# A graph network on one core: the work between its first and second pass over the edges, in one pipeline instead of three stages

## The diff under test

`nodes_0`, `table_1` and `keep_nodes` are gone. The nodes are loaded by SP in `first_pass`, into `x0`, which that pass doesn't use otherwise. A new block `first_nodes` does the rest in seven parts of 14 blocks (two halves of 7, each with its own PSUM banks), written out without a loop: the nodes of a part are normalized by themselves, and its table is made while the next part goes through the node stage. The copies into `cat` and out of the table's PSUM are on ACT now; the cut-off and the addition of the nodes are one instruction; each part is stored to `x_d` and `t1_d` when it is done. The extract leaves out the three removed functions and the allocation of tiles and semaphores.

```diff
-def nodes_0(nc, m, x, Wt, b):
...
+        s_clear, s_nodes = m.sem("nodes_cleared"), m.sem("nodes_in")
...
             for b in range(2):
                 sp.dma_start(ea[:, b], ea_v[:, b * CH:(b + 1) * CH, :]).then_inc(s_ea[b], 16)
+            sp.wait_ge(s_clear, 1)
+            load_nodes(sp, m.x, table, s_nodes)
...
             sp.wait_ge(s_kept, 48)
+            sp.wait_ge(s_nodes, 32)
...
+            dve.memset(m.x[:, WINS - 1, :], 0.0).then_inc(s_clear, 1)
             dve.memset(m.acc[:], 0.0).then_inc(s_ones, 1)
...
-def table_1(nc, m):
...
+def first_nodes(nc, m, Wt, b):
...
+    BK = 2 * BLK
+    BLOCKS = WINS // BK
...
+        cat, catT, xT = sb("cat", [P, 2, BK, 2 * D]), sb("catT", [2 * D, 2, BLK, P]), sb("xT", [D, 2, BLK, P])
+        h, sq, tab = sb("h", [P, BK, D]), sb("sq", [P, BK, D]), sb("tab", [P, WINS, W])
+        mean, var, rstd = [sb(n, [P, BK]) for n in ("mean", "var", "rstd")]
...
+        @block.sync
+        def _(sp):
+            sp.dma_start(w_sb[:], Wt).then_inc(s_in, 16)
+            sp.dma_start(b_sb[:], b.unsqueeze(0).broadcast_to([P, D])).then_inc(s_in, 16)
+            t1 = m.t1_d.rearrange("(j p) w -> p j w", p=P)
+            for p in range(BLOCKS):
+                sp.wait_ge(s_dve, (p + 1) * PER)
+                sp.dma_start(m.x_d[:, part(p), :], m.x[:, part(p), :]).then_inc(s_out, 16)
+                sp.wait_ge(s_tab, 2 * (p + 1))
+                sp.dma_start(t1[:, part(p), :], tab[:, part(p), 0:ROW1]).then_inc(s_out, 16)
+            sp.wait_ge(s_out, 32 * BLOCKS)
+        @block.vector
+        def _(dve):
+            pre, link = Link(dve, s_pre), Link(dve, s_dve)
+            pre(dve.tensor_scalar(inv[:], m.acc[:, :, D:D + 1].rearrange("p j o -> p (j o)"), 1.0, None, ALU.max))
+            pre(dve.reciprocal(inv[:], inv[:]))
+            def mean_of_edges(p):
+                if p >= 2:
+                    dve.wait_ge(s_turned, 2 * (p - 1))
+                return dve.tensor_tensor(cat[:, p % 2, :, D:2 * D], m.acc[:, part(p), 0:D], bc(inv[:, part(p)], 2, D), ALU.mult)
+            pre(mean_of_edges(0))
+            assert pre.n == PRE
+            dve.wait_ge(s_wT, 1)
+            dve.tensor_copy(wT[:], ph[:, 0, 0:D]).then_inc(s_pre, 1)
+            mean_of_edges(1).then_inc(s_pre, 1)
+            dve.wait_ge(s_in, 32)
+            for p in range(BLOCKS):
+                x = m.x[:, part(p), :]
+                link.turn(0, p, PER)
+                for t in range(2):
+                    dve.wait_ge(s_mm, 2 * p + t + 1)
+                    link(dve.tensor_tensor(h[:, t * BLK:(t + 1) * BLK, :], ph[:, t, 0:BLK * D].rearrange("p (j d) -> p j d", d=D),
+                                           bc(b_sb[:], 1, BLK), ALU.add))
+                link(dve.scalar_tensor_tensor(out=x, in0=h[:], scalar=0.0, in1=x, op0=ALU.max, op1=ALU.add))
+                link(dve.reduce_sum(mean[:], x, AX.X))
+                link(dve.tensor_scalar(mean[:], mean[:], 1.0 / D, None, ALU.mult))
+                link(dve.tensor_tensor(x, x, bc(mean[:], 2, D), ALU.subtract))
+                link(dve.tensor_tensor(sq[:], x, x, ALU.mult))
+                link(dve.reduce_sum(var[:], sq[:], AX.X))
+                link(dve.tensor_scalar(var[:], var[:], 1.0 / D, LN_EPS, ALU.mult, ALU.add))
+                if p + 2 < BLOCKS:
+                    link(mean_of_edges(p + 2))
+                else:
+                    link(dve.memset(h[:, 0, 0:1], 0.0))
+                assert link.n == STATS
+                dve.wait_ge(s_root, p + 1)
+                link(dve.reciprocal(rstd[:], rstd[:]))
+                link(dve.tensor_tensor(x, x, bc(rstd[:], 2, D), ALU.mult))
+                assert link.n == PER
+            dve.wait_ge(s_tab, 2 * BLOCKS)
+            dve.tensor_copy(m.ssr[:], tab[:, :, D:W]).then_inc(s_tab, 1)
+            dve.wait_ge(s_tab, 2 * BLOCKS + 1)
+            split(dve, Link(dve, s_split), tab[:, :, D + HEADS:W], m.srb[:], HEADS)
 
         @block.tensor
         def _(pe):
+            def turn(p):
+                pe.wait_ge(s_copied, p + 1)
+                if p < 2:
+                    pe.wait_ge(s_pre, PRE if p == 0 else PRE + 2)
+                else:
+                    pe.wait_ge(s_dve, (p - 2) * PER + STATS)
+                for t in range(2):
+                    if p >= 2:
+                        pe.wait_ge(s_xT, 2 * (p - 2) + t + 1)
+                    elif p == 1:
+                        pe.wait_ge(s_catT, t + 1)
+                    for j in range(BLK):
+                        ins = pe.transpose(pt[:, t, j, :], cat[:, p % 2, t * BLK + j, :], m.ident[:])
+                    ins.then_inc(s_turned, 1)
+            def product(p):
+                if p == 0:
+                    pe.wait_ge(s_pre, PRE + 1)
+                else:
+                    pe.wait_ge(s_dve, (p - 1) * PER + 2)
+                for t in range(2):
+                    pe.wait_ge(s_catT, 2 * p + t + 1)
+                    for j in range(BLK):
+                        ins = pe.matmul(ph[:, t, j * D:(j + 1) * D], catT[:, t, j, :], wT[:], start=True, stop=True)
+                    ins.then_inc(s_mm, 1)
+            def turn_nodes(p):
+                pe.wait_ge(s_dve, (p + 1) * PER)
+                for t in range(2):
+                    pe.wait_ge(s_catT, 2 * min(p + 1, BLOCKS - 1) + t + 1)
+                    for j in range(BLK):
+                        ins = pe.transpose(pt[0:D, t, j, :], m.x[:, p * BK + t * BLK + j, :], m.ident[:])
+                    ins.then_inc(s_xturned, 1)
+            def score(p):
+                for t in range(2):
+                    pe.wait_ge(s_xT, 2 * p + t + 1)
+                    if p >= 1:
+                        pe.wait_ge(s_tab, 2 * (p - 1) + t + 1)
+                    for j in range(BLK):
+                        ins = pe.matmul(po[:, t, j * W:(j + 1) * W], xT[:, t, j, :], m.rhs1[:], start=True, stop=True)
+                    ins.then_inc(s_prod, 1)
+            pe.wait_ge(s_in, 32)
+            pe.transpose(ph[:, 0, 0:D], w_sb[:], m.ident[0:D, 0:D]).then_inc(s_wT, 1)
+            for p in range(BLOCKS + 1):
+                if p < BLOCKS:
+                    turn(p)
+                    product(p)
+                if p >= 1:
+                    turn_nodes(p - 1)
+                    score(p - 1)
 
         @block.scalar
         def _(act):
+            def copy_nodes(p):
+                act.copy(cat[:, p % 2, :, 0:D], m.x[:, part(p), :]).then_inc(s_copied, 1)
+            def take(p):
+                for t in range(2):
+                    act.wait_ge(s_prod, 2 * p + t + 1)
+                    act.copy(tab[:, half(p, t), :], po[:, t, 0:BLK * W].rearrange("p (j w) -> p j w", w=W)).then_inc(s_tab, 1)
+            def turned_nodes(p):
+                for t in range(2):
+                    act.wait_ge(s_xturned, 2 * p + t + 1)
+                    if p >= 1:
+                        act.wait_ge(s_prod, 2 * (p - 1) + t + 1)
+                    act.copy(xT[:, t], pt[0:D, t, 0:BLK, :]).then_inc(s_xT, 1)
+            copy_nodes(0)
+            copy_nodes(1)
+            for p in range(BLOCKS + 1):
+                if p < BLOCKS:
+                    for t in range(2):
+                        act.wait_ge(s_turned, 2 * p + t + 1)
+                        if p >= 1:
+                            act.wait_ge(s_mm, 2 * (p - 1) + t + 1)
+                        act.copy(catT[:, t], pt[:, t, 0:BLK, :]).then_inc(s_catT, 1)
+                if p >= 1:
+                    turned_nodes(p - 1)
+                if p < BLOCKS:
+                    act.wait_ge(s_dve, p * PER + STATS - 1)
+                    act.activation(rstd[:], var[:], ACT.Sqrt).then_inc(s_root, 1)
+                if p >= 1:
+                    take(p - 1)
+                if p + 2 < BLOCKS:
+                    copy_nodes(p + 2)
 
 
...
-def keep_nodes(nc, m):
...
 def table_2(nc, m, weight):
@@ -2026,9 +2062,7 @@
                 with nc.sbuf_tensor("tab_u", [P, 2, STEPS], U32) as m.tab_u, nc.sbuf_tensor("tab_f", [P, 2, STEPS], F32) as m.tab_f:
                     step_plan(nc, m, dst, (src, dst, etype, w.rearrange("e a -> (e a)")), True, True)
                     first_pass(nc, m, x, edge_attr, W1, W1e, a1)
-                nodes_0(nc, m, x, W0, b0)
-            table_1(nc, m)
-            keep_nodes(nc, m)
+                first_nodes(nc, m, W0, b0)
         with nc.sbuf_tensor("ef", [P, STEPS, HEADS], F32) as m.ef:
             score_table(nc, m)
             attention_pass(nc, m)
```

More of the change, by code:

```diff
@@ L983, in _ @@
                                 pt[:, g % 2, :, 0:n]).then_inc(s_copied, 1)
-def table_1(nc, m):
+def first_nodes(nc, m, Wt, b):
+    BK = 2 * BLK
+    BLOCKS = WINS // BK
+    assert BLOCKS * BK == WINS
     W = D + 2 * HEADS
@@ L990, in sb @@
         def sb(n, shape, dt=F32):
[L991 to L997, removed]
@@ L998, in table_1 @@
-        block = ctx.enter_context(nc.Block())
+            return ctx.enter_context(nc.sbuf_tensor(f"fn_{n}", shape, dt))
```

(19 more changed lines are left out.)

## The computation

```
agg = segment_sum(x[src] * w, dst);  cnt = segment_sum(1, dst)
h   = relu(concat([x, agg / max(cnt, 1)]) @ W.T + b)      # W: 64 x 128
x   = layernorm(x + h)                                    # end of layer 0
Wn  = einsum('hfi,ni->nhf', W1, x)                        # layer 1: 4 heads of 16
# per edge: leaky_relu(a_s.Wn[src] + a_r.Wn[dst] + a_e.We), softmax per receiver, sum of alpha * Wn[src]
```

## Baseline

| | |
|---|---|
| time, median of 3 | 18126.14 us (18124.72 to 18126.78) |
| profiled execution | 18121.26 us, its span 18119.5 us |
| busy share of the span | PE 46%, DVE 51%, ACT 25%, POOL 69% |
| first gather of the first pass | 164.70 us |
| last addition of the first pass ends | 4225.70 us |
| first gather of `score_table` | 4564.24 us |
| mean granted clock of TensorE | 0.907 |

### Its profile

The page is one execution under the profiler, slowest core; times in us unless marked ns, Lnnn a source line. Parts: engine busy times, 40 slices in busy tenths (PEclk is TensorE's granted clock), DMA queues, the critical chain, the costliest instruction groups (busy, mean ns, idle before and its releaser), DMA issues. The chain is left out here.

```text
span 18119.5 us, 245435 instructions
## 1 busy us (share of the span) xinstructions
PE 8266.3 (46%) x37230; PEld 7307.0 (40%) x37231; DVE 9241.2 (51%) x26702; ACT 4564.0 (25%) x18499; POOL 12578.9 (69%) x13216
## 2 busy tenths in 40 slices
PE   3444433334555555555173333333333444444443
PEld 3444433333455555555123333333332444444443
DVE  4333333333677777777416777743334444444444
ACT  2222222221222222222011211100001444444443
POOL 7777777772677777777306777777773777777775
PEclk9999999999999999999999999999999555555555
DMA  2111111110433333333221111111111222222222
GB/s 59 43 42 42 39 26 26 26 26 15 105 85 85 85 85 85 85 85 85 61 100 46 26 26 26 39 35 26 26 26 33 53 53 54 53 53 53 53 53 46
DMA packets 719833, 937.97 MB, mean 52 GB/s; under 512 B 303486, under 2 KB 331004, under 8 KB 717366
## 3 DMA queue, kind: packets, MB, share of 16 engines
q0 software_dynamic: 423856, 454.56, 12.5%
q1 hardware_dynamic: 295818, 481.92, 8.4%
HBM read 723.02 MB, written 206.21 MB: 51 GB/s over the span
## 5 line engine op out<-in xcount | busy, mean ns | idle before, releaser
L838 POOL DMA_INDIRECT l_rows<-t_d,l_idx_st x3232 | 3106.7, 961 | 1720.4 <-issue 957.8
L1173 POOL DMA_INDIRECT gat_rows<-t_d,gat_idx_st x3232 | 3068.6, 949 | 1006.5 <-issue 935.9
L1845 POOL DMA_INDIRECT p_rows<-x_d,p_idx_st x3232 | 3067.9, 949 | 994.2 <-issue 956.2
L614 POOL DMA_INDIRECT l_rows<-in_x,l_idx_st x3232 | 3062.7, 948 | 994.7 <-issue 980.5
L850 PE MATMUL l_ps<-l_rows,l_oh 128*128 128x64 f32 x6464 | 1482.8, 424 | 2645.4 <-DMA l_rows<-t_d,l_idx_st 1324.2
L626 PE MATMUL l_ps<-l_msg,l_oh 128*128 128x65 f32 x6464 | 1482.2, 421 | 2311.8 <-DVE acc L341 1668.3
L850 PEld LDWEIGHTS l_ps<-l_rows,l_oh 128*128 128x128 f32 x6464 | 1409.1, 330 | 2720.5 <-issue 2562.8
L626 PEld LDWEIGHTS l_ps<-l_msg,l_oh 128*128 128x128 f32 x6464 | 1409.0, 330 | 2394.9 <-DVE acc L341 2181.8
L341 DVE TENSOR_TENSOR acc<-acc,l_ps 128x65 f32 x3232 | 723.8, 224 | 2603.3 <-DVE acc L341 1792.8
L1277 PE MATMUL gat_ps<-gat_msg,gat_oh 128*128 128x72 f32 x6464 | 1488.6, 425 | 1059.1 <-DVE gat_msg L1337 1059.1
L1277 PEld LDWEIGHTS gat_ps<-gat_msg,gat_oh 128*128 128x128 f32 x6464 | 1409.2, 330 | 1175.7 <-DVE gat_tot L1357 1142.5
(11 more groups left out here) (295 smaller groups left out, 11687.1 us busy)
## 6 DMA issues: line engine op xcount, KB each, us to landing
cur_d<-gat_cur SPq DMA_DIRECT2D x404, 288.0 KB
gat_keyrow<-keyb_d SPq DMA_DIRECT2D x404, 256.0 KB
p_keyrow<-keyb_d SPq DMA_DIRECT2D x404, 256.0 KB, 3.3
l_rows<-in_x,l_idx_st POOLq DMA_INDIRECT x3232, 2.4
gat_rows<-t_d,gat_idx_st POOLq DMA_INDIRECT x3232
l_rows<-t_d,l_idx_st POOLq DMA_INDIRECT x3232, 2.4
p_rows<-x_d,p_idx_st POOLq DMA_INDIRECT x3232
t_d<-t_tab SPq DMA_DIRECT2D x98, 512.0 KB, 2.6
```

Source lines behind the costliest of these rows:

```text
L614: pool.indirect_dma_start(rows[:, r, s, :], None, table, bass.IndirectOffsetOnAxis(idx_st[:, r, s:s + 1], 0)).then_inc(s_rows[r], 16)
L838: pool.indirect_dma_start(rows[:, r, s, :], None, table, bass.IndirectOffsetOnAxis(idx_st[:, r, s:s + 1], 0)).then_inc(s_rows[r], 16)
L1173: pool.indirect_dma_start(rows[:, r, s, :], None, m.t1_d, bass.IndirectOffsetOnAxis(idx_st[:, r, s:s + 1], 0)).then_inc(s_rows[r], 16)
L1845: pool.indirect_dma_start(rows[:, r, s, :], None, m.x3_d, bass.IndirectOffsetOnAxis(idx_st[:, r, s:s + 1], 0)).then_inc(s_rows[r], 16)
```

## Measured

The kernel now needs 1.2% less time.

The changed kernel takes 17905.18 us (median of 4 runs, 17901.58 to 17914.61) against 18125.43 us (4 runs): a ratio of 0.988, 95% interval 0.9865 to 0.9894. The change does what the forecast says, and its sum took too much for PE.

What follows compares the result with a forecast made beforehand. Passes paced by POOL, with a 338.5 us stretch between them that nothing overlaps; pipelined at PE's pace, 3.8 + 127.4 + 6.0 + 6.7 plus 4.5 gives 148.4, a gain of 190 us: 17936 us, range 17922 to 17964.

Steps and rivals of the forecast that it cites:

- the part on PE: New block: PE's groups at about 0.22 us a step, 18.2 us a part, 127.4 us for seven parts.
- hand-overs: Between PE's 56 groups in the new block: 0.08 us each, 4.5 us in all.
- The rival on the clock: The granted clock, read as 1.00 before, falls ahead of `table_2` and makes the kernel slower; chance 3%.
- The forecast's own sign of being wrong: One of the signs named for a wrong forecast: a clock under 1.00 ahead of `table_2`.
- the node load at nothing: Loading the nodes during the first pass costs nothing, since POOL runs two groups (20 us) ahead.
- one large hold-up ahead of the products of part 1: ACT's order puts part 0's root ahead of part 1's copies, so PE loses 6.0 us, once.
- the tail: From the last scores through the last part's store to the next gather: 6.7 us.
- PE as the pace: In the new block PE is busiest, 18.2 us a part against about 10 on DVE and 6.2 on ACT.
- the head: From the last addition to PE's first transposes, with only weights and bias still loaded: 3.8 us.
- A hold-up in every part: Rival: ACT's root or a copy delays PE in each part, six more hold-ups of 6.0 us, 17972 us; chance 8%.
- the forecast added 4.9 for the median of before: The old kernel's median lies 4.9 us above its profiled execution, turning 17931 into 17936.
- its own range: The pipeline as worked out (82%): 17926, without hand-over cost and with half the hold-up, to 17945.

Runs made afterwards that it cites:

- again: The changed kernel run once more, unchanged, for its time and a second trace: 17899.26 us, ratio 0.988.
- act_fill: The changed kernel with ACT's copies of part p + 1 ahead of part p's root, plus 12 unneeded PE products filling the 4.40 us pause: 17871.3 us, ratio 0.9863.
- t2_wide: The changed kernel with ACT's reordered copies, the filled pause, DVE feeding `table_2` one block earlier, and 128-row products there in place of 64: 17588.43 us, ratio 0.9683.
- act_order: The changed kernel with ACT making the transposed copies of part p + 1 ahead of the root of part p: 17877.2 us, ratio 0.9866.
- both: The changed kernel with ACT's copies of part p + 1 ahead of part p's root and DVE feeding `table_2` one block earlier: 17767.98 us, ratio 0.9806.
- load_back: The changed kernel with the node load put back behind the bias load of the new block, out of the first pass: 17915.23 us, ratio 0.9886.
- t2_fill: The changed kernel with three unneeded 128 by 128 PE products per block of `table_2`: four executions 17711 to 17715 us, two 17930 to 17933, ratio 0.9774.
- t2_feed_fill: The changed kernel with ACT's reordered copies, filled pause, earlier DVE feed and three unneeded products per `table_2` block: four executions 17683 to 17701 us, two 17942 to 17943.
- t2_feed: The changed kernel with DVE feeding `table_2` one block earlier, so that PE need not wait for it: 17785.1 us, ratio 0.9815.
- before_fill: The kernel before, with nine unneeded PE products per turn of the node stage and five per turn of the table: 18091.55 us in one run.

## Looking back

### Why the prediction was wrong, by its own steps

**The failed step** is the part on PE: a step of 0.22 us taken as fixed, so seven parts at 18.2 us or 127.4 us, and 4.5 us more for hand-overs. From PE's first transposes to the end of the last scores it was 4356.16 - 4230.83 = 125.3 us. Less the pauses of 5.84, 2.98 and 2.03 us that is 114.5, not 131.9. Of the 17.4 us between, 12.9 (127.4 - 114.5) come from the groups at 0.114 us a step. The other 4.5 are the hand-overs, which cost nothing: a part without a pause at a clock of 0.50 takes 4303.86 - 4285.66 = 18.2 us. In `again` the short groups save 24.5 us (115.1 us from the first transposes to the end of the scores, less pauses of 12.2). The number 0.218 was read correctly from the earlier trace rows; what it stood for was wrong: it is the step at a clock of 0.50, and at 1.00 the step is 0.114. That the loading of weights fixes it was an assumption, which no run shows. Two groups of rows seemed to speak for a fixed step, and both readings came from one mistake. The earlier trace rows show 1.00 in an idle stretch, which was the column before its first record. And the earlier trace rows have the same 3.8 us on both sides of the supposed fall: in the changed kernel these 16 records take 3.81 us at a clock of 0.50 (L1936 at 13785.33), so that is the lower level on both. Two traces of the first pass, of `act_fill` and of `t2_wide`, settle it:

```profile
0.00:2000.00 2000.00, 922.48 (x4111) 870.00 (x4112) 756.18 (x3269) 489.94 (x2156) 1491.43 (x1577) 1.00 0.19 48
```

```profile
0.00:2000.00 2000.00, 921.27 (x4111) 868.83 (x4112) 754.44 (x3268) 488.90 (x2151) 1491.63 (x1576) 0.56 0.21 48
```

4111 records take 922.48 us at "1.00" and 921.27 at 0.56 (1.00 up to some 220 us, 0.50 from there on). A pause of PE did come ahead of long groups: in `act_order` 28 records take 3.31 us ahead of the pause of 4.40 us and 6.25 behind it, at a clock of 0.52 from 4243 to 4266.

**The rival on the clock** had the direction wrong for the same reason: the earlier trace rows have 1057 ns a record, the time that such records have at 0.50 in the changed kernel (1058), so it was the lower level already. No run shows a lower one in this stage, and none what a fall from there would cost. The forecast's own sign of being wrong, a clock under 1.00 ahead of `table_2`, came: in the first trace of the changed kernel the column reads 0.50 there (8825 to 9335), and the records are as long as under the 1.00 of before:

```profile
L1648 PE MATMUL t_po<-t_w,t_xT x392: 1057/1058/1221, 8825.5 to 9334.9; 64*128 64x512 f32 x196
```

From its first product to its last the stage takes 396 us in `both` and 180 in `t2_wide`, so 216 us lay there to be had.

**Right:** the node load at nothing (994.6 us of idle POOL, and `load_back`); one large hold-up ahead of the products of part 1 (5.84 us for 6.0) from ACT's order; the tail (6.3 us from the last scores to the gather, for 6.7); PE as the pace, while its clock is at 0.50 (busy for all of 4285.66 to 4303.86).

**Small misses:** the head took 4.5 us for 3.8, since the bias landed after 3.0 us. Pauses of 2.98 us ahead of part 3's products and 2.03 at the end weren't foreseen: they appear behind short groups (3.34 and 3.59 us for 28 records), when PE meets ACT and DVE. A hold-up in every part, the rival at 8%, is this in small.

**The sum.** The stretch of the profiled execution is 12.3 us under the forecast: short groups on PE -12.9, hand-overs -4.5, pauses +4.9 (10.85 for 6.0), head +0.7, tail -0.4. The passes behind it are 5.0 us shorter than before, the first pass 0.7 longer. That execution is 9.4 us over the median of its kernel (the stretch of `again` was 10 us shorter still), and the forecast added 4.9 for the median of before: together the 31 us between 17936 and 17905. Why the passes behind the stretch are 5 to 11 us shorter, no run shows. POOL's wait for `gat_msg` there isn't it: 48.8 us before, 35.0 in the first trace, but 56.1 in `again`, where those passes are the shortest. One small sum of the forecast is off: without hand-overs (4.5 us) and with half of the hold-up (3.0) its own range begins at 17928.5, not 17926, which changes nothing.

**Still open:** what brings the second fall at 4311 in the first trace, where PE had no pause longer than 0.44 us, and what decides in which executions of `t2_fill` and `t2_feed_fill` the clock rises. In `table_2` the products with 128 rows ran at a clock of 1.00 (592 ns a record, `t2_wide`) where those with 64, fed alike, stayed at 0.50 (1054 in `t2_feed`, 1057 in `both`); the times divide in the same way: all five executions of `t2_wide` take 17559 to 17593 us, all nine of `t2_feed` and `both` 17762 to 17788. Whether the rows of the products did it isn't shown apart from the wider transposes, `act_fill`'s edit 4500 us ahead and the other chip; the chip alone doesn't, since two executions of `t2_feed_fill` were slow on it. Why rows should count, no run shows.

### What to carry to other kernels

Before the duration of a PE group is taken as a floor, find the same shape at the other level of the clock: here a column that had not changed yet read 1.00 for records at 0.50, and the step that halved elsewhere (0.218 to 0.114 us) was the proof. A pipeline that takes pauses out of PE can gain more than the pauses (`act_order`: 22 us for a hold-up of 5.81), and an order of ACT or DVE that leaves a few microseconds of pause can cost more than them (`act_fill`: ten us of stretch for a pause of 4.40). Where PE sets the pace and holds half of its rows, try the same products with the other rows filled by zeros; here that version was the fastest, though what raised the clock in it isn't fully taken apart.

### What the runs showed of the hardware that was not expected

- The 14-record products of the kernel before take 3.25 us or 1.77 in `before_fill`, by what PE does around them; transposes 1.75 or 0.98 for 7.
- 390 us of 64-row products without a pause left the granted clock at 0.50 (`t2_feed`), and so did 400 us of them mixed with 128-row products in one execution of `t2_fill`; with 128 rows throughout it was 0.99 from 8800 to 8820 and 1.00 over the stage (`t2_wide`).
- Unneeded products made a kernel faster: 30 us in `before_fill`, some 190 us in four of six executions of `t2_fill`.
- Stores of 512 KB every 1.83 us (282 GB/s) didn't hold PE up: busy for all of 175 us (`t2_wide`).
